# Graph attention layer: one transposing transfer for both halves of a tile's probabilities

### Which function is being tuned?

```python
h = jnp.maximum(_layernorm(x, axis=-1), 0.0)
q = (h @ Wq).reshape(8, n, d); k = (h @ Wk).reshape(8, n, d); v = (h @ Wv).reshape(8, n, d)
a = jnp.einsum('hnd,hmd->hnm', q, k) * d ** (-0.5) + adj + adj
a = jnp.where(adj == 0.0, -1000000.0, a)
a = jax.nn.softmax(a, axis=-1)
a = jnp.where(adj == 0.0, 0.0, a)
out = jnp.einsum('hnm,hmd->hnd', a, v).transpose(1, 0, 2).reshape(n, 8 * d)
return x + out @ Wout
```

### What does the change do?

p_hi and p_lo lie next to each other in p_raw, and so do their places in pT. One transfer of 128 x 4096 elements takes the place of two of 128 x 2048. It is issued when the low half is made (p_split), where the high half's transfer was issued when the high half was made (p_hi_ready). Each transfer adds 16 to its semaphore, so the counts waited for go from 32 to 16 a tile. The other computation is as it was.

```diff
+        p_both = p_raw.bitcast(f16)[:, 0:2 * N]
...
-            def turn_hi(made, applied, u):
-                sp.wait_ge(p_hi_ready, made)
+            def turn_p(made, applied, u):
+                sp.wait_ge(p_split, made)
                 sp.sem_inc(turn_steps, 1)
                 if applied is not None:
                     sp.wait_ge(y_filled, applied)
                     sp.sem_inc(turn_steps, 1)
-                sp.dma_start_transpose(pT[:, u, 0, :, :], p_hi).then_inc(p_turned[u], 16)
-            def turn_lo(made, u):
-                sp.wait_ge(p_split, made)
-                sp.sem_inc(turn_steps, 1)
-                sp.dma_start_transpose(pT[:, u, 1, :, :], p_lo).then_inc(p_turned[u], 16)
+                sp.dma_start_transpose(pT[:, u, :, :, :].rearrange("p s t n -> p (s t) n"), p_both
+                                       ).then_inc(p_turned[u], 16)
...
             for u in range(2):
-                turn_hi(u + 1, None, u)
+                turn_p(u + 1, None, u)
                 load_raw(1, u, u + 2)
-                turn_lo(u + 1, u)
...
                 for u in range(2):
                     load_raw(j + 1, u, 2 * j + u + 2)
-                    turn_hi(*counts[u], u)
-                    turn_lo(counts[u][0], u)
+                    turn_p(*counts[u], u)
...
-                pe.wait_ge(p_turned[u], 32 * (T // 2 * h + i) + 32)
+                pe.wait_ge(p_turned[u], 16 * (T // 2 * h + i) + 16)
...
-                    act.wait_ge(p_turned[1 - u], 32 * (T // 2 * h + i + u))
+                    act.wait_ge(p_turned[1 - u], 16 * (T // 2 * h + i + u))
                 act.activation(p_hi, a[:, u, :], ACT.Copy).then_inc(p_hi_ready, 1)
```

### What did one profiled run look like?

The page is one execution under the profiler, slowest core; times in us unless marked ns, Lnnn a source line. Parts: engine busy times, 40 slices in busy tenths (PEclk is TensorE's granted clock), DMA queues, the critical chain, the costliest instruction groups (busy, mean ns, idle before and its releaser), DMA issues.

```text
span 1838.0 us, 29993 instructions
## 1 busy us (share of the span) xinstructions
PE 1709.7 (93%) x10272; PEld 1007.2 (55%) x10272; DVE 1103.1 (60%) x1839; ACT 775.9 (42%) x799; POOL 102.2 (6%) x69
## 2 busy tenths in 40 slices
PE   1768888899999999999999999999999999999996
PEld 1554444665557555764557555675557655575553
DVE  7856676356565566556565566655565566555664
ACT  2446666243444434433434434434433434433442
POOL 0213333100000000000000000000000000000000
PEclk9889999999999999999999999999999999999999
DMA  7138888348882688538883588727784488836884
GB/s 274 60 103 232 240 240 237 89 128 198 205 195 57 165 193 197 136 84 196 205 196 78 143 195 194 181 51 185 203 198 99 120 196 196 203 67 149 220 213 104
DMA packets 561860, 304.40 MB, mean 166 GB/s; under 512 B 535344, under 2 KB 541488, under 8 KB 542512
## 3 DMA queue, kind: packets, MB, share of 16 engines
q1 hardware_dynamic: 541856, 163.61, 43.7%
q10 hardware_dynamic: 16128, 117.45, 18.3%
q0 software_dynamic: 3856, 23.07, 3.4%
HBM read 148.90 MB, written 20.97 MB: 92 GB/s over the span
## 4 chain that ended last, share of the span: by engine, by line
PE 67%; issue 16%; DVE 7%; ACT 5%; DMA 2%; POOL 1%; ACTq 0%; DVEq 0%; SPq 0%; POOLq 0%
PE yps L387 18%; PE work L377 9%; PE yps L389 9%; PE work L379 9%; PE work L378 9%; PE work L322 4%; PE work L324 4%; PE work L323 3%; ACT p_raw L471 3%; PE work L335 1%; DMA pT<-p_raw 1%; PE work L337 1%; PE work L336 1%; DVE a L717 1%; DVE p_raw L733 1%
## 5 line engine op out<-in xcount | busy, mean ns | idle before, releaser
L387 PE MATMUL yps<-vw,pT 128*128 128x512 f16 x2048 | 684.8, 384 | 39.7 <-DMA pT<-p_raw 39.6
L389 PE MATMUL yps<-vw,pT 128*128 128x256 f16 x2048 | 564.2, 275 | 0.0
L460 ACT ACTIVATE a<-a,shift,kappa 128x2048 f32<-128x2048 f32 x128 | 268.0, 2094 | 672.8 <-DVE shift L725 672.8
L733 DVE TENSOR_TENSOR p_raw<-a,p_raw 128x2048 f16<-128x2048 f32 x112 | 256.7, 2292 | 369.3 <-ACT p_raw L471 369.3
L377 PE MATMUL work<-kT,qT 128*128 128x512 f16 x1024 | 390.4, 381 | 17.6 <-DVE kT L631 7.6
L378 PE MATMUL work<-kT,qT 128*128 128x512 f16 x1024 | 389.6, 380 | 0.0
L379 PE MATMUL work<-kT,qT 128*128 128x512 f16 x1024 | 389.4, 380 | 0.0
L387 PEld LDWEIGHTS yps<-vw,pT 128*128 128x128 f16 x2048 | 202.4, 99 | 291.7 <-issue 40.6
L717 DVE CUSTOM_DVE_ANT_0 a<-work,bias 128x1024 f32<-128x1024 f32 x256 | 304.4, 1222 | 70.0 <-PE work L379 40.0
L471 ACT ACTIVATE p_raw<-a 128x2048 f16<-128x2048 f32 x128 | 244.5, 1910 | 64.5 <-DMA pT<-p_raw 50.0
L389 PEld LDWEIGHTS yps<-vw,pT 128*128 128x128 f16 x2048 | 202.3, 99 | 35.7
(11 more groups left out here) (96 smaller groups left out, 1624.6 us busy)
## 6 DMA issues: line engine op xcount, KB each, us to landing
bias<-bias_dram ACTq DMA_DIRECT2D x112, 1024.0 KB, 4.9
p_raw<-in_adj_dram SPq DMA_DIRECT2D x16, 1024.0 KB, 5.0
bias_dram<-bias POOLq DMA_DIRECT2D x16, 1024.0 KB, 4.7
pT<-p_raw SPq DMA_TRANSPOSE x256, 4.5
kT<-in_x_dram SPq DMA_DIRECT2D x4, 512.0 KB, 6.1
vw<-in_L_gnn_Wq_dram SPq DMA_DIRECT2D x1, 2048.0 KB, 13.2
a<-in_L_gnn_Wk_dram SPq DMA_DIRECT2D x1, 2048.0 KB, 17.7
p_raw<-in_L_gnn_Wout_dram SPq DMA_DIRECT2D x1, 2048.0 KB, 23.0
```

Source lines behind the costliest of these rows:

```text
L387: pe.matmul(yps[:, u, :], pT[:, u, 0, m, :], vw[:, m, :, :].rearrange("p s d -> p (s d)"), start=(m == 0), stop=False)
L389: last = pe.matmul(yps[:, u, D:2 * D], pT[:, u, 1, m, :], vw[:, m, 0, :], start=False, stop=(m == T - 1))
L460: act.activation(a[:, u, :], a[:, u, :], ACT.Exp, bias=shift[:, u:u + 1], scale=kappa[:, 0:1], accum_out=row_sum[:, u:u + 1])
L733: dve.tensor_tensor(p_lo, a[:, u, :], p_hi, ALU.subtract).then_inc(p_split, 1)
```

### What were the times without the change?

| what | value |
|---|---|
| measured, median of 3 runs (lowest to highest) | 1840.6 us (1837.66 to 1842.02) |
| profiled execution, span | 1838.0 us |
| TensorE matmuls busy | 1709.7 us, 93% |
| VectorE / ScalarE busy | 1103.1 us, 60% / 775.9 us, 42% |
| TensorE busy from 1060 to 1080 us | 19.92 of 20 us |
| granted clock, mean of the span | 0.984 |
| TensorE's product waits for pT (DMA) | 39.6 us in 15 waits |
| ScalarE's high half waits for pT (DMA) | 50.0 us in 14 waits |

### What was expected?

The prediction took TensorE as full before and the cycle through the one buffer p_raw as the pace after: 98 loop tiles x 1.4 us = 137 us on top of 1838 us, giving 1975 us, range 1900 to 2050.

### Faster or slower?

Run time went up by 19.8%.

The time went from 1839.6 us to 2205.6 us (median of four runs each; for the kernel before, one more than in the table of times before): ratio 1.198, 95% interval 1.195 to 1.201. The change costs 366 us; 1975 us had been forecast, in a range of 1900 to 2050.

The account below looks back on a forecast made before the run.

Parts of the forecast that it names:

- TensorE was full with little slack beside it, and that one issue less gives nothing: Steady loop: TensorE busy 19.92 of 20 us, tile about 10.4 us; removed issues on SyncE's idle queue give nothing.
- the later start closes a cycle through the buffer: Loop tiles: the next high half must wait for the joint transfer's landing before p_raw is free, about 1.4 us a tile.
- TensorE waits because VectorE drains the next scores only after the low half: Tile loop: TensorE waits too, since VectorE drains the next scores only after the low half; no separate size given.
- the joint transfer lands in 7.5 us, 8.5 at most: Joint transfer out of p_raw: 1.6 fixed plus 5.6 us, its tail meeting the bias load; 7.5 us, between 6.8 and 8.5.
- A cycle of 11.8 us: Loop tiles: high half 1.91, low half 2.29, issue about 0.1, landing 7.5, sum 11.8 us against 10.4 (11.1 to 12.8).
- the first head hides its share: First head, paced by more work, and the head boundaries: they hide about as much as they add.
- The rival stated: Joint transfer lands within 6.0 us, cycle under 10.4, time 1838 us, unchanged or slightly faster; chances: faster 0.06, within 0.2% 0.07.

### Why was the prediction wrong in size, with the cycle it named confirmed?

**The main cause.** The two halves of a tile's probabilities lie in one buffer, and the next tile's high half may be written only when the transfer out of it has landed. With the joint transfer that transfer starts only after the low half. So high half (1.9 us), low half (2.3 us) and transfer (9.4 us in the median) follow one another for every tile, and the loop of tiles goes from 10.50 to 13.76 us a tile; over the 98 loop tiles of the seven later heads that is 319 of the 369 us between the two profiled spans. Alternating two buffers, with the transfer as slow as it was, brought the loop back to 10.47 us a tile and the kernel from 2205.6 to 1903.2 us. A second effect makes the cycle this long: the 1 MB bias load on another queue meets the end of the transfer and delays its landing from 6.7 to some 9.5 us. With that load issued just after the high half, ahead of the transfer, the joint kernel took 1934.9 us, so 271 of the 366 us need the collision, and 95 us remain without it.

**That TensorE was full with little slack beside it, and that one issue less gives nothing: held, but for 10 us.** The loop before went at 10.5 us between high halves in the mean, and TensorE was busy for 19.92 of 20 us. With both transfers late and the collision below out of the way, the first transfer's issue lies on the cycle, and merging was worth 10 us (1934.9 against 1944.5 us).

**That the later start closes a cycle through the buffer: held.** The two transfers left apart, but both issued after the low half, took 2166.0 us, 326 us more than before, with nothing merged.

**That TensorE waits because VectorE drains the next scores only after the low half: for the most part not.** TensorE waited for 271.1 us in 112 waits for the transposed probabilities to land (39.6 us before), and for 60.2 us in 68 waits for VectorE ahead of the scores (7.1 us before). The cycle through the buffer does not depend on this step.

**That the joint transfer lands in 7.5 us, 8.5 at most: this term failed.** The sum of the data of both halves (5.6 us) and one fixed part (1.6 us) gave 7.2 us, and 0.3 us was added for the bias load that meets the transfer's tail. The sum was near: the transfer takes 6.7 us when nothing meets it. Its parts were not quite right, as they took a share of 56.1% for elapsed time. Such a share adds up packet times, and reads 116.3% when one transfer has the engines alone: at the 217 GB/s measured then, 1.05 MB is an estimated 4.8 us of data, which leaves 1.9 us fixed. The addition of 0.3 us was the term that failed. With the bias load issued 3.9 us after the transfer, the landing came at 9.5 us: nearly all the data had been moved by 1281 us, after 6.4 us, and the last 32 small packets came among the load's, until 1284 us. Here a load that meets only the last few tenths of a microsecond of the data delayed the landing by most of its own length. With every bias load of the tile loop issued just after the high half, ahead of the transfer, the same joint kernel took 1934.9 us, 271 us less, with 11.13 us a tile; 10 of the 271 us lie in the last tiles of the first head. A cycle of 11.8 us had been forecast, 1.4 us above the pace before; 13.76 was measured, 3.26 us above it. The 1.86 us between them, 98 times, are 182 us of the miss of 231 us.

The Trainium skill, page "DMA: Bandwidth & Descriptors", section "Queues, rings and completion order", says that each DMA engine takes turns between its queues packet by packet, and that a transfer's closing increment lands only after every earlier write of that engine, those of other queues among them. The trace agrees as far as it goes: 32 packets, as many as two for each of the 16 engines, are left over while 128 of the load's pass. Whether each of them waited for a turn or for the load's writes it does not show.

**That the first head hides its share: this step failed too, for 47 us.** It took its pace from this same cycle already: before, ScalarE's high half waited there up to 4.5 us a tile for a transfer, in 13.0 us a tile. After, a tile takes 15.6 us: high half 1.9, low half on GpSimd 4.1, landing 9.3. Here the 1 MB that meets the transfer is the store of the bias, issued at 189.57 us just ahead of the transfer at 189.80 us. With the two transfers left apart but both late, the first head took as long (312.3 us against 312.1 joint and 264.7 before), so the loss comes from the late start; with every bias load of the tile loop moved behind the high half it was 10 us less (301.6 us). Two buffers, which acted only from the second head on, left it in place. The store was not moved in any run, so its part in them is read from the trace and not shown.

**The sum again.** Forecast 137 us = 98 x 1.4 (14 loop tiles in each of seven heads) + 0 for the rest. Measured 369 us between the spans = 98 x 3.26 (319) + 47 for the first head + 3 for the two ends, less 1 at the boundaries. The rival stated, a landing within 6.0 us that leaves the time unchanged, was not near: the least landing was 6.6 us.

### What carries over to other kernels?

Before two transfers are joined, ask when the earlier one could start, and who waits for both to land: joining moves the first to the start of the last, and if a single buffer stands behind them, that delay is paid in every turn. Write out the cycle through such a buffer (writers, issue, landing) and set it beside the pace of the loop; where it comes out longer, try a second buffer: here it took 302 us off the kernel, and a faster landing 271 us. And for a transfer on such a cycle look at what other queues issue in the few microseconds before it lands: here the only thing done for the faster landing was to issue a load just after the high half instead of ahead of it.

### What did the runs show of the hardware that was not expected?

- A load of 1 MB on another queue that meets only the tail of a transposing transfer of 1 MB made it land 2.8 us later (9.5 against 6.7 us), about the time of the load's own data, not a share of the few tenths that overlap. With two late transfers, 0.33 us in the distance from the first transfer's issue to the load's (3.89 or 3.56 us) made the difference between a landing of 5.1 and one of 7.8 us.
- Alone, the joint transposing transfer keeps the DMA engines at some 217 GB/s (0.87 MB from 1276 to 1280 us), and its issue holds SyncE's queue for 4.8 us, where each of two single ones took about 2 us.
- TensorE's granted clock was 1.00 in the full loop before, which is the level of 2.4 GHz, and 0.94 on the mean over 1260 to 1288.1 us after, so partly at the level of 1.2 GHz, where TensorE was busy for 22.6 of 28.1 us and stood idle between tiles. Its mean matmul of 512 columns went from 384 to 408 ns. TensorE is no member of the loop's cycle, so its clock does not set the pace there.
